# Neighbourhood attention inside a four-layer kernel: half of the value copies, the late scores and the first projection are placed later or in pieces

**Profiler page.** How to read it: one execution, slowest core, us unless ns; L and a number is a source line. 1 busy time by engine, 2 the same in 40 slices (tenths; PEclk the granted TensorE clock), 3 DMA queues, 4 the chain that set the end, 5 groups by cost and what they waited for, 6 DMA issues and landing times. The chain is left out here.

```text
span 985.6 us, 13609 instructions; the slowest of 8 cores (975.8 to 985.6 us)
## 1 busy us (share of the span) xinstructions
PE 890.0 (90%) x4921; PEld 611.8 (62%) x4934; DVE 647.0 (66%) x1290; ACT 487.8 (49%) x812; POOL 297.3 (30%) x273
## 2 busy tenths in 40 slices
PE   6879999999998999999886697499899999996997
PEld 3535555555555788887565586399677776752553
DVE  2668989889885865546886366572661245577675
ACT  3478877788884522323273367353222222212775
POOL 0056767676663001100077445040640000000000
PEclk9889999999999999999987799699899999997999
DMA  5000000000000000000265422400000000000000
GB/s 115 1 0 1 1 0 1 1 1 1 0 1 30 1 1 1 0 1 9 48 166 156 145 84 69 120 1 1 1 1 0 1 1 1 1 1 1 12 12 22
DMA packets 39138, 24.81 MB, mean 25 GB/s; under 512 B 2720, under 2 KB 38176, under 8 KB 39072
## 3 DMA queue, kind: packets, MB, share of 16 engines
q1 hardware_dynamic: 38528, 23.68, 8.9%
q10 hardware_dynamic: 544, 0.26, 0.1%
HBM read 18.68 MB, written 8.91 MB: 28 GB/s over the span
## 5 line engine op out<-in xcount | busy, mean ns | idle before, releaser
L394 POOL TENSOR_TENSOR l_exps_low<-l_exps,l_exps_high 128x512 fp32r<-128x512 f32 x128 | 161.2, 1288 | 74.3 <-ACT l_exps_high L343 74.2
L411 DVE TENSOR_SCALAR_CACHE_REDUCE l_exps<-l_score 128x1024 f32<-128x1024 f32 x128 | 151.5, 1219 | 5.3 <-PE l_score L204 5.1
L331 ACT ACTIVATE l_exps<-l_exps,l_neg_max 128x4096 f32<-128x4096 f32 x32 | 119.0, 3718 | 3.1 <-DVE l_neg_max L416 0.2
L343 ACT ACTIVATE l_exps_high<-l_exps 128x512 fp32r<-128x512 f32 x128 | 75.6, 623 | 52.7 <-PE l_work L227 35.7
L227 PE MATMUL l_value<-l_exps,l_h_scaled 128*128 128x512 f32 x150 | 76.5, 591 | 0.0
L79 PE MATMUL l_work<-l_ahead_conv_high,l_ahead_w_low 128*128 128x512 f32 x144 | 67.0, 466 | 0.0
L436 DVE TENSOR_TENSOR l_x_ch<-l_x_ch,l_value 128x512 f32<-128x512 f32 x70 | 48.0, 687 | 16.9 <-PE l_value L227 15.8
L81 PE MATMUL l_work<-l_ahead_conv_high,l_ahead_w_high 128*128 128x512 f32 x144 | 57.7, 400 | 0.0
L80 PE MATMUL l_work<-l_ahead_conv_low,l_ahead_w_high 128*128 128x512 f32 x144 | 57.6, 400 | 0.0
L79 PE MATMUL l_value<-l_exps_high,l_tok_low 128*128 128x512 f32 x128 | 53.8, 420 | 3.8 <-DVE l_exps_low L868 2.7
L227 PE MATMUL l_work<-l_exps,l_h_scaled 128*128 128x512 f32 x106 | 54.9, 600 | 0.2 <-ACT l_h_scaled L352 0.2
(11 more groups left out here) (298 smaller groups left out, 2131.2 us busy)
## 6 DMA issues: line engine op xcount, KB each, us to landing
l2a_v_tile<-l_v_regions SPq DMA_DIRECT2D x32, 196.0 KB
l_v_regions<-l_v SPq DMA_DIRECT2D x8, 336.0 KB
l_y<-whole_tok_b SPq DMA_DIRECT2D x8, 256.0 KB, 3.5
whole_tok_a<-l_y SPq DMA_DIRECT2D x4, 512.0 KB, 7.7
l_v<-l2a_n_tok SPq DMA_DIRECT2D x8, 256.0 KB
l2b_w_stage<-in_l_w SPq DMA_DIRECT2D x1, 1152.0 KB, 8.8
whole_tok_a<-in_x SPq DMA_DIRECT2D x2, 512.0 KB, 7.7
out<-whole_tok_b SPq DMA_DIRECT2D x4, 256.0 KB, 2.3
```

The lines of the kernel that those rows point to most:

```text
L331: act.activation(exps[:, slot, :], exps[:, slot, :], ACT.Exp, bias=neg_max[:, slot:slot + 1], accum_out=total[:, slot:slot + 1]).then_inc( ...
L343: act.activation(exps_high[:, i % HALVES, :], exps[:, t % RING, c * CHUNK:(c + 1) * CHUNK], ACT.Copy).then_inc(exps_high_ready, 1)
L394: pool.tensor_tensor(exps_low[:, i % HALVES, :], exps[:, t % RING, c * CHUNK:(c + 1) * CHUNK], exps_high[:, i % HALVES, :].bitcast(F32), A ...
L411: dve.tensor_scalar(exps[:, slot, q * QUARTER:(q + 1) * QUARTER], score_ps[i % 2][:, :], 1.0, None, ALU.mult, ALU.max, accum_out=quarter_m ...
```

**Old kernel.**

- Median of 3 runs: 990.04 us (986.58 to 991.07)
- Profiled execution, its time and its span: 987.86 us, 985.6 us (slowest of 8 cores; 975.8 to 985.6)
- TensorE busy: 890.0 us, 90%
- VectorE / ScalarE / GpSimd busy: 647.0 / 487.8 / 297.3 us
- The unit loop, first turn to last values: about 533.5 to 615.1 us of the span
- Loads of the v tile: 32 transfers of 196 KB
- Copies into the six inner regions of a chunk: 8 transfers of 336 KB

**Computes.**

```python
def _neighborhood_attention(x, qkv_w, qkv_b, rpb, proj_w, proj_b):
    # nh = 4 heads of 32, K = 7, H = W = 64
    qkv = (x @ qkv_w + qkv_b).reshape(B, H, W, 3, nh, hd)
    q, k_, v = (qkv[0] * scale, qkv[1], qkv[2])      # after a transpose
    ih, rh = _neigh_idx(H, K)
    iw, rw = _neigh_idx(W, K)
    kg = k_[:, :, ih][:, :, :, :, iw]
    vg = v[:, :, ih][:, :, :, :, iw]
    attn = jnp.einsum('bnywc,bnykxjc->bnyxkj', q, kg)
    attn = attn + bias
    a = softmax over the 49 neighbours
    out = jnp.einsum('bnyxkj,bnykxjc->bnyxc', a, vg)
    return out @ proj_w + proj_b
h = x + _neighborhood_attention(_ln(x, ln1_g, ln1_b), ...)
```

**Change tried.** The copies of each v chunk are divided by group: regions 0 to 3 are copied before the units as now (by two transfers), and regions 4 to 7 are copied by two transfers issued behind the loads of units 3 to 9 (two chunks behind unit 3's load, one behind each of the others). A load of the second group waits for its chunks' later copies. The second group's scores of bank 0 are made in two parts, after units 2 and 3, those of bank 1 after units 6 and 7. The first group's projection is made one bank at a time after units 10 to 13, with VectorE's addition to the residual one bank per step to match; each of the four turn banks has its own order of uses.

```diff
@@ -1012,32 +1012,38 @@
             return sum(len(pieces(i % BLOCKS)) for i in range(k + 1))
 
         CLEAR_LATE = {1: (6, 3 * DVE_TILES), 5: (7, CHUNKS * DVE_TILES)}
-        PROJECT_AT = BLOCKS + 1
-        bank_uses = [("unit", k) for k in range(PROJECT_AT + 1)] + [("project", 0)]
-        bank_uses += [("unit", k) for k in range(PROJECT_AT + 1, UNITS)] + [("project", 1)]
+        PROJECT_AT = BLOCKS + 2
+        SCORES_AT = {2: (0, 0), 3: (0, 2), BLOCKS - 2: (1, 0), BLOCKS - 1: (1, 2)}
+
+        def uses_of_bank(j):
+            uses = [("unit", k) for k in range(UNITS)] + [("project", 1)]
+            uses.insert(PROJECT_AT + j + 1, ("project", 0))
+            return uses
+
+        bank_uses = [uses_of_bank(j) for j in range(4)]
 
         def dense_of(u):
             return dense[:, u, :, :] if u < CLEARED_EARLY else dense_late[:, u - CLEARED_EARLY, :, :]
 
         FIRST_LOADS = {4: 0, 5: 1, 6: 2}
-        STORED, SPREAD = 16, 3 * 16
-
-        def spread_values(sp, g):
-
-            sp.wait_ge(v_stored[g], STORED)
-            for blocks in (range(1, BLOCKS - 1), (0, BLOCKS - 1)):
+        STORED, SPREAD = 16, (3 * 16, 5 * 16)
+        SECOND_SPREAD = {V_RING + max(g - 1, 0): [g - 1, g] if g == 1 else [g] for g in range(1, CHUNKS)}
+
+        def spread_values(sp, g, group):
+
+            sp.wait_ge(v_stored[g], STORED if group == 0 else SPREAD[0])
+            edge, inner = ((0,), (1, 2, 3)) if group == 0 else ((BLOCKS - 1,), (4, 5, 6))
+            for blocks in (inner, edge):
                 source = v_img[SIDE * g:SIDE * g + SIDE, 0:1, 0:1]
-                y0, y1 = (region_start(b) for b in blocks[0:2])
-                runs = [[(y1 - y0) * C, len(blocks)], list(source.ap[0]), [1, REACH * C]]
-                at = v_region[blocks[0]:blocks[-1] + 1:blocks[1] - blocks[0], SIDE * g:SIDE * g + SIDE, :]
-                sp.dma_start(at, bass.AP(source.tensor, source.offset + y0 * C, runs)).then_inc(v_stored[g], 16)
+                runs = [[SIDE * C, len(blocks)], list(source.ap[0]), [1, REACH * C]]
+                at = v_region[blocks[0]:blocks[-1] + 1, SIDE * g:SIDE * g + SIDE, :]
+                sp.dma_start(at, bass.AP(source.tensor, source.offset + region_start(blocks[0]) * C, runs)).then_inc(v_stored[g], 16)
 
         def load_values(sp, k):
             group, u = divmod(k, BLOCKS)
-            if group == 0:
-                for g in (0, 1) if u == 0 else (u + 1,) if u + 1 < CHUNKS else ():
-
-                    sp.wait_ge(v_stored[g], SPREAD)
+            for g in (0, 1) if u == 0 else (u + 1,) if u + 1 < CHUNKS else ():
+
+                sp.wait_ge(v_stored[g], SPREAD[group])
             for c in range(2):
                 keys = (region_start(u) + WIN * c) * REACH
                 sp.dma_start(v_tile[0:KEYS, k % V_RING, :, c, :],
@@ -1058,14 +1064,16 @@
                 sp.wait_ge(v_copied, g + 1)
                 sp.dma_start(v_v[:, 4 * g:4 * g + 4, :], v_stage[:, 4 * g:4 * g + 4, :]).then_inc(v_stored[g], 16)
                 if g >= 1:
-                    spread_values(sp, g - 1)
+                    spread_values(sp, g - 1, 0)
                 if g in FIRST_LOADS:
                     load_values(sp, FIRST_LOADS[g])
-            spread_values(sp, CHUNKS - 1)
+            spread_values(sp, CHUNKS - 1, 0)
             for k in range(V_RING, UNITS):
 
                 sp.wait_ge(unit_done, k - V_RING + 1)
                 load_values(sp, k)
+                for g in SECOND_SPREAD.get(k, ()):
+                    spread_values(sp, g, 1)
 
         @block.gpsimd
         def _(pool):
@@ -1116,8 +1124,8 @@
                 pool.wait_ge(inverse_ready, k + 1)
                 if k >= BLOCKS:
 
-                    for made in turn_made:
-                        pool.wait_ge(made, bank_uses.index(("unit", k - BLOCKS)) + 1)
+                    for j, made in enumerate(turn_made):
+                        pool.wait_ge(made, bank_uses[j].index(("unit", k - BLOCKS)) + 1)
                 for i, n, start, step, _, _ in pieces(u):
                     at = (start - region_start(u)) * REACH
                     pool.tensor_tensor(grid(dense_of(u)[:, i, at:at + 1], (2 * KEYS + REACH * step, n), (1, KEYS)), logits[:, s, i:i + n, :],
@@ -1175,23 +1183,25 @@
 
             pe.wait_ge(k_split, CHUNKS)
 
-            def scores(group, half):
-
-                pe.wait_ge(diag_ready, 2 * HEADS * (group + 1))
-                if group > 0:
-
-                    pe.wait_ge(biased, pieces_until(BLOCKS // 2 * (half + 1) - 1))
+            def scores(group, half, first, end):
+                if first == 0:
+
+                    pe.wait_ge(diag_ready, 2 * HEADS * (group + 1))
+                    if group > 0:
+
+                        pe.wait_ge(biased, pieces_until(BLOCKS // 2 * (half + 1) - 1))
                 x0 = SPAN_START[half]
-                for m in range(PER_GROUP):
+                for m in range(first, end):
                     b = PER_GROUP * group + m
                     y0 = region_start(b)
                     for step, (q, k) in enumerate(PARTS):
                         mm = pe.matmul(score_ps[half][:, 0:SPAN * REACH], q_diag[:, q, b * P:(b + 1) * P], k_img[k][:, x0:x0 + SPAN, y0:y0 + REACH],
                                        start=(m == 0 and step == 0), stop=(m == PER_GROUP - 1 and step == len(PARTS) - 1))
-                mm.then_inc(scored, 1)
+                if end == PER_GROUP:
+                    mm.then_inc(scored, 1)
 
             def bank_free(use, j):
-                n = bank_uses.index(use)
+                n = bank_uses[j].index(use)
                 if n > 0:
 
                     pe.wait_ge(turn_used[j], n)
@@ -1212,9 +1222,9 @@
                 if k >= 2:
 
                     pe.wait_ge(out_taken, k - 1)
-                for used in turn_used:
-
-                    pe.wait_ge(used, bank_uses.index(("unit", k)) + 1)
+                for j, used in enumerate(turn_used):
+
+                    pe.wait_ge(used, bank_uses[j].index(("unit", k)) + 1)
                 for m in range(PER_GROUP):
                     for c in range(2):
                         for h in range(HEADS):
@@ -1224,31 +1234,31 @@
                                            turned[0:KEYS, k % T_RING, c:2 * SIDE:2, a:a + SIDE], start=(c == 0), stop=(c == 1))
                 mm.then_inc(unit_done, 1)
 
-            def project(group):
+            def project(group, banks):
 
                 pe.wait_ge(out_taken, BLOCKS * (group + 1))
 
                 flat = o_band[:, group, :, :, :].rearrange("p m y x -> p (m y x)")
-                for j in range(4):
+                for j in banks:
                     bank_free(("project", group), j)
                     for m in range(4):
                         t = 4 * j + m
                         mm = pe.matmul(turn_ps[j][:, m * P:(m + 1) * P], flat[:, t * P:(t + 1) * P], proj_w[:, :], start=True, stop=True)
                     mm.then_inc(turn_made[j], 1)
 
-            scores(0, 0)
-            scores(0, 1)
+            scores(0, 0, 0, PER_GROUP)
+            scores(0, 1, 0, PER_GROUP)
             for k in range(UNITS):
                 turn(k)
                 if k >= 1:
                     values(k - 1)
-                if k == BLOCKS // 2:
-                    scores(1, 0)
-                if k == PROJECT_AT:
-                    project(0)
-                    scores(1, 1)
+                if k in SCORES_AT:
+                    half, m = SCORES_AT[k]
+                    scores(1, half, m, m + 2)
+                if PROJECT_AT <= k < PROJECT_AT + 4:
+                    project(0, (k - PROJECT_AT,))
             values(UNITS - 1)
-            project(1)
+            project(1, range(4))
 
         @block.scalar
         def _(act):
@@ -1288,8 +1298,8 @@
 
             act.activation(warm[:, :], eps[:, :], ACT.Exp)
             def take_turned(k):
-                n = bank_uses.index(("unit", k)) + 1
                 for j in range(4):
+                    n = bank_uses[j].index(("unit", k)) + 1
 
                     act.wait_ge(turn_made[j], n)
                     if k >= T_RING:
@@ -1436,11 +1446,11 @@
                 dve.wait_ge(sum_ready, k + 1)
                 dve.reciprocal(inverse[:, s, :], sums[:, s, :]).then_inc(inverse_ready, 1)
 
-            def add_projected(group):
-                n = bank_uses.index(("project", group)) + 1
+            def add_projected(group, banks):
 
                 dve.wait_ge(res_ready, BLOCKS * (group + 1))
-                for j in range(4):
+                for j in banks:
+                    n = bank_uses[j].index(("project", group)) + 1
 
                     dve.wait_ge(turn_made[j], n)
                     t = 16 * group + 4 * j
@@ -1449,7 +1459,7 @@
 
             def res_stats(b):
 
-                dve.wait_ge(turn_used[b % 4], bank_uses.index(("project", b // 4)) + 1)
+                dve.wait_ge(turn_used[b % 4], bank_uses[b % 4].index(("project", b // 4)) + 1)
```

(8 more changed lines are left out.)

**Estimate beforehand.** The prediction took the unit loop to be bound by hand-overs, not one engine; 9 - 3 + 3.3 = 9.3 us off 990.0 gave 980.7 us, forecast as 980.5 us, range 973 to 988 us.

**Effect.** Change in run time: -1.3%.

The changed kernel takes 975.52 us (975.09 to 976.26, 4 runs) against 990.08 us before. The ratio is 0.9869 with a 95% interval of 0.9843 to 0.9895: 13 us faster by the ratio, in an interval of 10 to 16 us. The profiled execution has a span of 973.7 us on its slowest core (965.8 to 973.7 us).

A forecast was written before the change was run, and what follows sets the result against it.

The forecast's parts named there:

- I take 6 of the 9.3 us of waits as gained: TensorE's waits for v tiles of units 2 and 3, 3.15 and 6.16 us: 6 us gained as half the bytes leave the queue ahead.
- 3 of the 4.8 us of scores: Second group's whole scores, 562.5 to 567.31: 3 of 4.8 us gained, as they now fall into time in which TensorE waits.
- I charge 3 us for tiles that come late: Deferred copies between the loads of units 3 to 9: a cost of 3 us for tiles made late by them.
- The rival that the prediction named: Copies delay each of seven loads by 2 us or more; 14 us or more of new waits, 992 us; no own chance.
- 3.3 us gained: Projection with bank 1's scores, 583.04 to 595.00: 8.8 us lost, less about 3 for scores and 2.5 for additions.
- priced the additions at 2.5 us: VectorE's four additions, now in steps that already take 4.24 us each: 2.5 us given back of the 8.8 us.
- 9 - 3 + 3.3: Whole sum: 9 us from waits and scores, less 3 us for late tiles, plus 3.3 us from the projection block: 9.3 us.

**Why the prediction was right, and which of its steps missed.**

The prediction was 980.5 us in a range of 973 to 988 us, faster with a chance of 0.78. The time is 975.5 us, in the range, and the gain was 13 to 15 us where 9.3 us were forecast. That the tile waits would shrink was right; the number is near partly by luck, as terms missed on both sides.

**The main cause.** Before the change, the DRAM copies of six of v's eight chunks stood in SyncE's queue ahead of the tile load of unit 2, and those of all eight ahead of the load of unit 3. TensorE stood still for 3.15 and 6.16 us until those tiles came, 9.3 us, and ran the work behind the waits at the lower clock: the values of units 2 and 3 took 1.94 instead of 1.10 us each, the turn of unit 4 took 2.67 instead of 1.95 us, and the twelve score matmuls took 4.91 instead of 3.06 us, 4.25 us in all. On this, the profiled core, 9.3 + 4.25 = 13.6 us. With the second half of the copies put behind the loads, and nothing else changed, the start of unit 5's turn came 13.7 us sooner after the first turn in the profiled core (20.05 against 33.78 us; 20.3 against 33.2 us as medians of the eight cores), and the kernel took 975.96 us, as fast as with the whole change. With the same smaller copies issued early instead, the waits were back (1.88, 0.83 and 7.29 us on the profiled core) and the kernel took 989.3 us.

**"I take 6 of the 9.3 us of waits as gained."** The mechanism was right and the size too small: all 9.3 us went. The deferred copies are 224 KB per chunk, 1.8 MB in all. The engines moved 158 GB/s over the 50 us from 503 to 553 before, so that is about 11.6 us of transfer taken out of the way (an estimate from these two numbers). Unit 3's load was issued 8.9 us sooner (542.99 instead of 551.93), as soon as unit 0 was done, where before it was issued 10.7 us after that. The Trainium skill, page "DMA: Bandwidth & Descriptors", section "Queues, rings and completion order", states that the DMAs of one issuing engine share one ring on each of the DMA engines, whose descriptors are taken in ring order. The trace before fits this, but does not show the order of descriptors: the load issued behind the copies at 551.93 gave its tile only at 560.5, and from 551.9 to 560.5 the engines moved 181 GB/s.

**The clock was left out of the sum.** The prediction read 4.8 us for the whole scores as their price. 1.85 us of that was the clock after the waits (granted 0.53 in that stretch, 1.00 once the waits were gone), and 2.4 us more lay in the values and the turn next to them. This missing term of 4.25 us is the largest on the profiled core. It differs between cores: what the stretch from the first turn to unit 5's turn had before, beyond its tile waits and the 20.3 us that it took with the late copies alone, is 1.5 to 4.7 us (an estimate from these three). On core 0 unit 2's tile was late by only 0.19 us, and the values of unit 2 and the turn of unit 4 ran in 1.10 and 1.96 us; the slow work came only behind the 8.43 us for unit 3's tile. The Trainium skill, page "TensorE: Matmul & The Clock Gate", section "What's actually happening", gives 1.2 GHz for an idle array and 2.4 GHz for a busy one; the trace agrees, with a granted clock of 1.00 before the waits and of 0.66 and 0.53 in the two stretches behind them.

**"3 of the 4.8 us of scores" gained, as the score matmuls fall into TensorE's waits.** This step failed. Scores made in two parts in units 2 and 3 hide in waits only while there are waits. With the tiles on time, whole scores gave 20.3 us from the first turn to unit 5's and spread ones 19.7 us: about half a microsecond. The scores did get 1.85 us cheaper, but by the clock, and as much when nothing but the copies was moved. VectorE waited only 1.45 us for the whole scores then, where it had waited 10.4 us when they stood behind the tile waits.

**"I charge 3 us for tiles that come late" by the deferred copies.** This term measured nothing. No core of the changed kernel waited for a v tile, and with the late copies left out altogether the kernel took 976.2 us. The loads of units 4 to 10, which now stand behind late copies, had time enough in the ring of three tiles. The rival that the prediction named, 992 us by copies that delay seven loads past the ring's slack, did not arise for the same reason.

**"3.3 us gained" in the block of projection and late scores.** This step failed too. With the first projection whole again the kernel took 975.3 us and the unit loop 68.0 us, against 67.9 us with it spread. The stretch from unit 5's turn to unit 11's did become 3.8 us shorter, but the rest of the loop became 4.1 us longer. TensorE's block went away, but VectorE, busy for 6.4 of the 7 us from 583 to 590 with bias, maxima, sums and statistics, took over the wait: 5.4 us idle for projection banks and 2.7 us of additions in its steps. (That VectorE is the cause is read from the trace; no run takes its additions alone out of the steps.) The prediction priced the additions at 2.5 us and not that each step of VectorE would also wait for a bank that TensorE makes only after its turn and values.

So the forecast 9 - 3 + 3.3 came near by terms that were wrong both ways. Measured on the profiled core, 13.6 us come from waits and clock; about 0.5 us come from the order of the scores, and nothing from the projection.

**What to carry to other kernels.**

Read the first late tile from the queue that brings it: what is issued ahead of it, and which of that is needed only later. Bytes moved behind the first loads cost nothing here, where the ring had slack. A wait on TensorE can be worth more than its length, as the work behind it may run at the lower clock: here 9.3 us of waits brought 4.25 us of slow matmuls on the profiled core, and 1.5 to 4.7 us on the eight. Work that is taken out of a block and spread over steps gains only if every engine has room in those steps.

**What the runs showed of the hardware beyond expectation.**

TensorE's clock can fall at a smaller gap than those of 3 and 6 us, and not on all cores of one run. In the changed kernel TensorE idles 2.19 us before the turn of unit 13. On the core of the profile page it goes on at 1.00, and the turn takes 1.95 us; on core 2 of the same run the turn takes 3.60 us and the last values end 70.6 us after the first turn, against 68.0 us. The turn on the page's core, then on core 2:

```profile
590.17 1.95 PE L1216 MATMUL l2a_turn<-whole_ident,l_l2a_dense 128*98 128x128 f32 x16 [2.19 <-POOL l_l2a_dense L1131]
```

```profile
589.86 3.60 PE L1216 MATMUL l2a_turn<-whole_ident,l_l2a_dense 128*98 128x128 f32 x16 [2.19 <-POOL l_l2a_dense L1131]
```

The two cores from 590 to 595, in the same order; the columns are the busy time of PE, PEld, DVE, ACT and POOL, the granted clock, the DMA share and GB/s:

```profile
590.00:595.00 5.00, 4.07 (x88) 3.61 (x88) 3.70 (x9) 3.19 (x6) 3.03 (x3) 1.00 0.10 25
```

```profile
590.00:595.00 5.00, 5.00 (x85) 4.53 (x86) 2.74 (x5) 3.29 (x6) 2.95 (x2) 0.67 0.01 2
```

Both had issued the same work up to there, within 0.4 us of each other. In the changed kernel the clock fell there on three cores of eight (2, 4 and 7; the turn took 3.40 to 3.60 us), on cores 2 and 4 once more before the turn of unit 15, and their loops are 68.8 to 70.6 us. With the late copies left out it fell on six of eight. With the late copies as the only change, the clock of cores 1 and 3 fell even at a gap of 1.68 us, before the turn of unit 14 (3.34 and 3.43 us instead of 1.95). Why it differs between cores is not shown. It is the reason that the loop without the late copies was 2.8 us longer as a median (70.7 against 67.9 us), while the kernel took 976.2 us against 975.5 us.
